# GpSimd makes the low half of the inner values for five of the shared net's twelve units

## The edit

GpSimd's stream gets `rest_hid` for units 2 to 6, placed between its expert splits: after splits 0 to 3 comes unit 2, after splits 4 and 5 unit 3, after split 6 units 4, 5 and 6, then splits 7 and 8. VectorE leaves these five out and, for the others, waits for the count of `hid_lo` to stand at its own unit's number.

```diff
+        POOLED = {2: 4, 3: 6, 4: 7, 5: 7, 6: 7}
...
             def _(pool):
...
-                for n in range(LOWERED):
+                def rest_hid(t):
+                    p, r = t % 2, slice(0, width(t % SH_TILES))
+                    pool.wait_ge(hid_lo, t)
+                    pool.wait_ge(hid_hi, t + 1)
+                    pool.tensor_tensor(hid_l[r, p, :], hid[r, p, :], hid_h[r, p, :].bitcast(F32), ALU.subtract)\
+                        .then_inc(hid_lo, 1)
+
+                low = 0
+                for t in POOLED:
+                    for n in range(low, POOLED[t]):
+                        first.split_lo(pool, early, n)
+                    rest_hid(t)
+                    low = POOLED[t]
+                for n in range(low, LOWERED):
                     first.split_lo(pool, early, n)
...
                 def rest_hid(t):
+                    if t in POOLED:
+                        return
                     p, r = t % 2, slice(0, width(t % SH_TILES))
+                    after(dve, hid_lo, t)
                     dve.wait_ge(hid_hi, t + 1)
                     dve.tensor_tensor(hid_l[r, p, :], hid[r, p, :], hid_h[r, p, :].bitcast(F32), ALU.subtract)\
                        .then_inc(hid_lo, 1)
```

## What the kernel has to compute

```python
top_w = top_w / jnp.sum(top_w, axis=-1, keepdims=True)
...
sgu = x2 @ sh_gu_w.T
sg, su = (sgu[..., :SHI], sgu[..., SHI:])          # SHI = 352
shared = jax.nn.silu(sg) * su @ sh_down_w.T
return hid + (routed + shared).reshape(b, s, h)
```

## Where the time went without the edit

| what | value |
|---|---|
| median of 3 runs | 1852.68 us (1844.54 to 3531.06) |
| profiled execution, own time / span | 1851.82 us / 1850.0 us |
| mean granted TensorE clock of the profiled execution | 0.951 |
| PE busy | 1717.5 us, 93% |
| DVE busy | 1160.6 us, 63% |
| ACT busy | 969.4 us, 52% |
| POOL busy | 526.4 us, 28% |
| sorting block, first to last DVE instruction | about 1529.4 to 1629.2 us of the span |

### Its profile

How to read it: one execution, slowest core, us unless ns; L and a number is a source line. 1 busy time by engine, 2 the same in 40 slices (tenths; PEclk the granted TensorE clock), 3 DMA queues, 4 the chain that set the end, 5 groups by cost and what they waited for, 6 DMA issues and landing times. The chain is left out here.

```text
span 1850.0 us, 34323 instructions
## 1 busy us (share of the span) xinstructions
PE 1717.5 (93%) x11713; PEld 1447.4 (78%) x11722; DVE 1160.6 (63%) x2650; ACT 969.4 (52%) x2475; POOL 526.4 (28%) x572
## 2 busy tenths in 40 slices
PE   7999997897699999999999999999999997879997
PEld 6666663655688888888888888888888886679985
DVE  6689893897656656556556655555555567844434
ACT  2588885586354545544455545444445543245552
POOL 4133321253411111111112111111111312377773
PEclk7799996898899999999999999999999998889999
DMA  4111121202110100100000021001000005143446
GB/s 153 60 37 37 32 82 41 81 38 95 24 38 1 46 13 1 47 12 12 28 28 27 13 77 35 12 1 35 12 12 1 1 1 169 48 139 117 125 147 225
DMA packets 49014, 97.39 MB, mean 53 GB/s; under 512 B 7477, under 2 KB 29157, under 8 KB 47775
## 3 DMA queue, kind: packets, MB, share of 16 engines
q1 hardware_dynamic: 40122, 72.44, 12.8%
q0 software_dynamic: 7584, 21.37, 3.9%
q10 hardware_dynamic: 1144, 1.40, 0.2%
HBM read 73.85 MB, written 20.97 MB: 51 GB/s over the span
## 5 line engine op out<-in xcount | busy, mean ns | idle before, releaser
L2064 POOL TENSOR_TENSOR hold_wq<-hold_wq,ca_rsum 128x512 f32<-128x512 f32 x128 | 133.4, 1042 | 807.9 <-DVE ca_rsum L2306 807.9
L1909 ACT ACTIVATE hold_wq<-hold_wq,ca_nb,ca_evens 128x128 f32<-128x128 f32 x256 | 123.4, 483 | 226.0 <-DVE ca_nb L2301 226.0
L1909 ACT ACTIVATE hold_wq<-hold_wq,ca_nb,c_rqs 128x128 f32<-128x128 f32 x256 | 123.3, 483 | 225.1 <-DVE ca_nb L2301 225.1
L712 DVE TENSOR_REDUCE a_mx<-a_s 128x2 f32<-128x512 f32 x256 | 164.7, 680 | 43.5 <-PE a_s L584 40.7
L503 ACT ACTIVATE a_prob<-a_s 128x512 f32<-128x512 f32 x256 | 146.7, 602 | 61.1 <-PE a_s L604 60.1
L2082 PE MATMUL ca_qk<-early_x,ca_wqkv_h 128*128 128x512 f32 x384 | 161.5, 421 | 11.3 <-DVE ca_wqkv_l L2251 11.3
L2084 PE MATMUL ca_qk<-early_x,ca_wqkv_l 128*128 128x512 f32 x384 | 152.3, 397 | 0.0
L2083 PE MATMUL ca_qk<-early_x,ca_wqkv_h 128*128 128x512 f32 x384 | 151.6, 395 | 0.0
L2203 PE MATMUL ca_acc<-ca_wo_h,ca_oT_h 128*128 128x256 f32 x512 | 145.1, 283 | 0.2 <-DVE ca_oT_l L2315 0.2
L2205 PE MATMUL ca_acc<-ca_wo_h,ca_oT_l 128*128 128x256 f32 x512 | 144.4, 282 | 0.0
L2204 PE MATMUL ca_acc<-ca_wo_l,ca_oT_h 128*128 128x256 f32 x512 | 144.3, 282 | 0.0
(11 more groups left out here) (452 smaller groups left out, 4865.2 us busy)
## 6 DMA issues: line engine op xcount, KB each, us to landing
early_big<-slot_results SPq DMA_DIRECT2D x16, 512.0 KB, 6.7
mw_raw<-in_d_expert_w SPq DMA_DIRECT2D x14, 352.0 KB, 3.5
a_heads<-a_osb SPq DMA_DIRECT2D x124, 32.0 KB
a_wraw<-a_heads SPq DMA_DIRECT2D x31, 128.0 KB, 2.1
token_rows<-early_rows SPq DMA_DIRECT2D x1, 2176.0 KB, 7.8
hold_wk<-in_c_wkT SPq DMA_DIRECT2D x1, 2064.0 KB, 8.0
hold_wq<-in_c_wqT SPq DMA_DIRECT2D x1, 2064.0 KB
hold_wq<-in_ctxT SPq DMA_DIRECT2D x1, 2048.0 KB, 9.1
```

The costliest lines, as they stand in the source:

```text
L712: dve.tensor_reduce(mx[:, b % 2, :, h], s1_bank(b, u)[:, :, :], AX.X, ALU.max)\
L1909: ins = act.activation(prob[:, p, b, :], prob[:, p, b, :], ACT.Exp, bias=nb[:, p, b:b + 1], scale=row_scale[layer][:, r:r + 1], accum_out= ...
L2064: pool.tensor_tensor(prob[:, k % 2, :, :], prob[:, k % 2, :, :], rsum[:, k % 2, :].unsqueeze(2).broadcast_to([P, GB, TOKENS]), ALU.mult)\
```

## On the chip

Change in run time: +0.21%.

The changed kernel took 1858.05 us in the median of 42 runs, against 1853.95 us for the kernel before in 42 runs. The ratio of the two is 1.0021 with a 95% interval of 1.0013 to 1.0029: 3.9 us slower, between 2.4 and 5.4. One execution of each kernel (3531.06 us before, 2763.16 us after) was a slow one and doesn't enter the ratio. The direction is as forecast and the time lies in the stated range; the forecast sum was 1.6 to 2.9 us, and 3.9 us lies above it.

What follows compares the result with a forecast made beforehand. The prediction took VectorE's stream to set the pace where the change acts: 5.0 to 6.25 us lost less 3.4 us saved, 1.6 to 2.9 us more. From 1852.68 us it forecast 1854.5 us, range 1846 to 1861 us.

Steps and rivals of the forecast that it cites:

- VectorE sets the pace in the stretch: From the first locate to the idle ahead of 1609.56, VectorE shows no gap; TensorE's find products and next units wait for it.
- Five low halves take 3.4 us off VectorE: The low halves leaving VectorE take 0.68 us each, so five of them take 3.4 us off its stream.
- GpSimd needs 1.25 us for each: By columns from its 704-column split of 1.72 us, GpSimd's 512 columns take 1.25 us, five of them 6.25 us.
- VectorE stands still for four fifths of GpSimd's time, all five fall among locates: VectorE's SBUF-only work stops while GpSimd computes; five operations cost 5.0 us, up to 6.25 us where they lengthen split runs.
- The low halves that come earlier are worth nothing: Earlier hid_lo lets ScalarE's gates and the down products start earlier, but TensorE next waits for locates; nothing counted.
- 1.6 to 2.9 us slower in sum: On VectorE's path to the end, 5.0 to 6.25 us lost less 3.4 us saved gives 1.6 to 2.9 us more.

## Review

### Why the prediction was right

The main cause of the measured outcome: GpSimd's computing holds up VectorE's `locate` instructions on the path that sets the end, and the five moved operations hold them up for longer than VectorE needed to make the low halves itself. The place is the stretch of VectorE's timeline from its product of gate and value of unit 3 to identify, the step that reads what `find` has found. There the stops, the time that locate instructions took beyond their usual 0.73 or 0.93 us for four, grew from 5.94 us to 10.51 us, by 4.57 us, while 3.0 us of work left VectorE; the stretch grew from 36.99 us to 38.66 us. With the five operations cut to 8 columns and every wait kept, it was 34.10 us. With nothing moved and five such operations added that nobody waits for, it was 42.31 us and the kernel took 6.1 us more than before (3.0 to 9.4).

Step by step:

- *VectorE sets the pace in the stretch.* Right. In the traces before and after it has no idle time there but 0.1 us. When five expert splits (`split_lo`) were taken off GpSimd in the kernel before, the whole kernel got 5.4 us faster (2.8 to 8.0) for 5.19 us in the stretch, and five operations added made it 6.1 us slower (3.0 to 9.4) for 5.32 us, so what is lost there does reach the end. The slack is thin: in a second trace of the changed kernel VectorE waited 1.09 us for TensorE's value products of unit 6, made at a granted clock of 0.50 and 0.56 where the first trace shows 0.58 and 0.87.
- *Five low halves take 3.4 us off VectorE.* The mechanism is right, the size a little off: 0.68 us is an instruction's duration, but the next one starts 0.60 us after it, since the end of one overlaps the start of the next. What goes is 3.0 us.
- *GpSimd needs 1.25 us for each.* Right: 1.26 to 1.32 us, scaled by columns from its split of 704.
- *VectorE stands still for four fifths of GpSimd's time, all five fall among locates.* Right in kind: 4.57 us of 6.4 us, 71%, against 80% to 100% forecast. Four of the five fell among locates; unit 5's, from 1595.24 to 1596.56, fell half under VectorE's product, which reads PSUM, took its usual 0.69 us, and left a stop of only 0.34 us.
- *The low halves that come earlier are worth nothing.* Right. ScalarE's silu of unit 4 began 7.5 us after VectorE's product of unit 3 before the change and 2.4 us after it with the change (1564.35 to 1571.87; 1566.73 to 1569.13), but its silu of unit 5 then waited 11.59 us for TensorE, which waited for locates. With the five operations cut to 8 columns the stretch was 34.10 us, where stops and saving alone give 34.13.
- *1.6 to 2.9 us slower in sum.* The stretch gave 1.67 us in one trace and 2.71 us in another, where 1.0 us of the difference was TensorE's lower clock. The timed differences were 3.9 us (2.4 to 5.4) and, in a second set of runs, 2.6 us (0.0 to 5.2).

The two errors of size point opposite ways, 0.4 us too much saving and 0.4 to 1.7 us too much in stops, so the sum came out at its lower end in the first trace. That they partly cancel is luck. The sum has nothing for what lies outside the stretch, and the timed 3.9 us lies above it. That the measured 1858.05 us lies in the stated range of 1846 to 1861 us says little, as that range is mostly the spread of executions.

What stays open is the part of the 3.9 us beyond the stretch. In the first pair of traces 2.57 us lay in the opening of the block, ahead of every moved operation, because TensorE's granted clock was at its lower level, 0.50, from the first product on, while in the trace before it fell to it later: the same work there took 13.12 us after and 10.50 us before. The opening took 34.96, 36.21 and 37.15 us in three kernels whose low halves stay on VectorE, and 35.15, 36.26, 37.53 and 38.16 us in four profiles of kernels where they move. The ranges overlap, so these seven profiles show no fixed cost of the change there; nor do they rule out a few tenths, or that the changed instruction streams tilt it.

Behind the stretch one thing came out alike in both traces of the changed kernel: GpSimd's first gather started 5.18 and 5.17 us after identify, against 4.56 us before. GpSimd's last expert split stands ahead of it in the stream, and it waited longer for ScalarE's high part. Whether these 0.6 us reach the end isn't shown: TensorE's first work on the gathered rows began 32.10 and 31.26 us after identify, against 31.51 us before.

### What to carry to other kernels

Moving work from VectorE to GpSimd isn't taking it away where VectorE runs instructions of the kinds that GpSimd holds up; here these were compares in SBUF, and the two engines took turns. Ask for the duration on GpSimd, not for its idle time: here 1.27 us of GpSimd cost VectorE 0.9 us and gave it 0.60 us. By these numbers such a move would pay where VectorE is then waiting or reads PSUM (the one operation that fell half under such a product cost 0.34 us), or where the operation is short on GpSimd; no run here is a full move of that kind. It is also worth asking what GpSimd already does beside such a stream: with ScalarE writing plain copies in place of five of GpSimd's subtractions the kernel took 5.4 us less. That kernel leaves the subtractions out, so it shows what the stops cost and is no way to be rid of them.

### What the runs showed of the hardware

Which of VectorE's instructions are held. A timeline of the changed kernel while GpSimd ran two splits, from 1545.78 to 1549.14:

```profile
1545.78 3.36 POOL L2547 TENSOR_TENSOR early_big<-mw_raw,early_big 128x704 fp32r<-128x704 f32 x2 [12.60 <-ACT early_big L2542]
```

```profile
1547.33 0.42 DVE L2946 TENSOR_TENSOR e_logits<-e_logits,e_l 128x256 f32<-128x256 f32 x1
1547.79 0.42 DVE L2947 TENSOR_REDUCE e_mx<-e_logits 128x16 f32<-128x256 f32 x1
1548.24 1.18 DVE L2948 TENSOR_TENSOR e_sh<-e_logits,e_mx 128x256 f32<-128x256 f32 x1
```

The sum with an operand in PSUM (`e_l`) and the reduction of one SBUF operand ran in 0.42 us; the subtraction of two SBUF operands, of the same size as the sum, took 1.18 us and ended just after GpSimd did. The bf16 compares of locate, one SBUF operand and a scalar, were held wherever GpSimd computed beside them, and in the kernel where it didn't they took 0.26 us at most for 128 columns. The Trainium skill, page "SBUF — State Buffer", section "Who interferes with whom", has a rule for this: VectorE's instructions with two SBUF inputs contend with a GpSimd instruction that reads SBUF, and so does `tensor_scalar` where it runs in a two-port mode, for a port pair that one engine holds for its whole instruction; those with at most one SBUF input outside such modes don't. The rows shown here agree with it, 1.18 us against 0.42 us; in which mode the compares ran no trace shows.

The engines alternate. In the kernel before, GpSimd ran three splits back to back from 1563.75 to 1568.79. The last of the four locate instructions that took 3.89 us in that time, by itself:

```profile
1567.14 1.70 DVE L2984 TENSOR_SCALAR mw_loose<-e_marks,e_lane_of 128x128 bf16<-128x128 bf16 x1
```

It took 1.70 us, about one split, and the three ahead of it 2.27 us in all; so VectorE got in again between two of GpSimd's instructions and then stood for the next. No locate instruction in the traces before and after took over 1.72 us. GpSimd was hardly held in return: the moved operations took 1.26 to 1.32 us in the changed kernel, among compares of 0.24 and 0.29 us and half under a product that reads PSUM alike.

GpSimd took 1276 ns (median) for the subtraction that VectorE makes in 680 ns, 1.9 times as long. The Trainium skill, page "GPSIMD Engine Reference", section "4.1 Engine selection", gives about twice for operations of two inputs; the trace agrees.
